# High parts of four outputs in the decay-product buffer, the last gate on VectorE, four outputs ahead of the variance in the last group

**Profiler page.** The page is one execution under the profiler, slowest core; times in us unless marked ns, Lnnn a source line. Parts: engine busy times, 40 slices in busy tenths (PEclk is TensorE's granted clock), DMA queues, the critical chain, the costliest instruction groups (busy, mean ns, idle before and its releaser), DMA issues.

```text
span 1693.7 us, 28918 instructions
## 1 busy us (share of the span) xinstructions
PE 1647.7 (97%) x9960; PEld 1385.1 (82%) x9960; DVE 1364.1 (81%) x2227; ACT 1170.4 (69%) x2448; POOL 996.0 (59%) x740
## 2 busy tenths in 40 slices
PE   6899999999999999999999999999999999999988
PEld 6678888888888887888878888888878888788877
DVE  7779996699848997499975998579983999859984
ACT  3269983699638995389845897379963899449970
POOL 2228881488706884268823787058851688318883
PEclk9999999999999999999999999999999999999999
DMA  3343221322212221223213222033212222123213
GB/s 113 114 142 94 88 58 31 130 82 94 64 65 86 93 85 42 90 86 94 63 39 113 93 82 83 8 125 99 89 51 81 88 82 83 38 100 94 82 51 124
DMA packets 78626, 140.58 MB, mean 83 GB/s; under 512 B 18321, under 2 KB 20369, under 8 KB 77329
## 3 DMA queue, kind: packets, MB, share of 16 engines
q1 hardware_dynamic: 78480, 138.73, 25.4%
HBM read 132.41 MB, written 6.30 MB: 82 GB/s over the span
## 4 chain that ended last, share of the span: by engine, by line
PE 74%; DVE 9%; ACT 5%; issue 5%; POOL 1%; DMA 0%; SPq 0%; POOLq 0%; ACTq 0%; DVEq 0%
PE ps L810 37%; PE ps L832 17%; PE ps L905 5%; PE ps L916 5%; PE ps L894 5%; PE ps L880 3%; ACT lm L1014 2%; DVE acc L1183 2%; DVE ow_r L1269 2%; DVE gT_r L1281 1%; DVE ps L1261 1%; DVE lm L1250 1%; DVE prev L1241 1%; PE ps L819 1%; ACT lm L1024 1%
## 5 line engine op out<-in xcount | busy, mean ns | idle before, releaser
L810 PE MATMUL ps<-xnT_hi,wh 128*128 128x512 f32 x1144 | 471.0, 412 | 5.6 <-PEq L46 5.2
L810 PE MATMUL ps<-xnT_hi,wl 128*128 128x512 f32 x1144 | 450.3, 394 | 0.0
L810 PE MATMUL ps<-xnT_lo,wh 128*128 128x512 f32 x1144 | 448.7, 392 | 0.0
L690 POOL TENSOR_TENSOR xdl<-xdt,sTg 128x512 f32<-128x512 f32 x128 | 161.2, 1259 | 286.8 <-issue 206.0
L1014 ACT ACTIVATE lm<-cb,sTg 128x128 f32<-128x128 f32 x1024 | 325.6, 392 | 0.0
L1183 DVE SCALAR_TENSOR_TENSOR acc<-ps,cpar,acc 128x1023 f32<-128x1023 f32 (+2 forms) x216 | 276.4, 1280 | 47.2 <-ACT acc L996 42.0
L684 POOL TENSOR_TENSOR wl<-wraw,wh 128x512 fp32r<-128x512 f32 x141 | 183.0, 1298 | 147.4 <-ACT wh L989 147.4
L810 PEld LDWEIGHTS ps<-xnT_hi,wl 128*128 128x128 f32 x1144 | 215.5, 188 | 48.1
L810 PEld LDWEIGHTS ps<-xnT_hi,wh 128*128 128x128 f32 x1144 | 216.5, 189 | 45.1 <-issue 7.6
L810 PEld LDWEIGHTS ps<-xnT_lo,wh 128*128 128x128 f32 x1144 | 216.7, 189 | 38.9
L714 POOL TENSOR_TENSOR sqa<-sqa,sqb 128x512 f32<-128x512 f32 x112 | 186.9, 1675 | 92.4 <-ACT sqb L1029 92.4
(11 more groups left out here) (208 smaller groups left out, 3019.7 us busy)
## 6 DMA issues: line engine op xcount, KB each, us to landing
cb<-cum_rows SPq DMA_DIRECT2D x128, 512.0 KB, 3.9
wraw<-wt_in SPq DMA_DIRECT2D x144, 256.0 KB, 3.0
ow<-owt_in SPq DMA_DIRECT2D x8, 2048.0 KB, 7.7
xin<-x_in SPq DMA_DIRECT2D x8, 256.0 KB, 4.9
ffn_factor<-ff SPq DMA_DIRECT2D x8, 256.0 KB, 4.5
xc<-ffn_factor SPq DMA_DIRECT2D x8, 256.0 KB, 2.8
xc<-x_in SPq DMA_DIRECT2D x8, 256.0 KB, 3.0
out<-th SPq DMA_DIRECT2D x8, 256.0 KB, 2.0
```

The source lines that it names most:

```text
L810: mm = pe.matmul(bank(proj_bank(n, h)), wt[:, n % 3, k * P:(k + 1) * P], xt[:, k, sl(h)], start=i == 0, stop=i == 3 * KT - 1)
```

**Old kernel.**

| what | us |
|---|---|
| median of three runs | 1694.77 |
| the profiled execution | 1695.44 |
| its span | 1693.7 |
| TensorE busy with products (PE) | 1647.7 (97%) |
| VectorE busy (DVE) | 1364.1 (81%) |
| ScalarE busy (ACT) | 1170.4 (69%) |
| GpSimd busy (POOL) | 996.0 (59%) |
| PE on the output products, line 832, in the chain that ended last | 17% |

**Reference program.**

```python
y = (y_intra + y_inter) + D * x                        # per group of 1024 channels
g = y * silu(gate)                                     # the gate
var = mean(g * g, axis=-1)                             # over the group's channels
g = g * rsqrt(var + EPS) * norm_w
s = g @ out_w.T                                        # summed over the groups
x = x + s * silu(ffn(xn))                              # the final chunks
```

**Change tried.** High parts of chunks 2, 3, 6 and 7 move from `e2` and `y` to `lm`, the buffer of the decay products, which is free after the last `intra`; the first write to `lm` in a group now waits for all outputs of the group before. ScalarE makes the high parts of chunks 1 to 3 in a row. VectorE makes the low parts of 1 and 2 ahead of the last `combine`, and the last gate itself. On TensorE output 0 goes ahead of the last `inter`. On GpSimd one low part of the output weights and the first gate of the last tile go earlier. After the last group eight bank slots replace four, the variance follows output 3, and VectorE makes the last addition. In the prologue one store of token scalars goes between the last stores of another tensor.

```diff
--- before.py
+++ after.py
@@ -156,10 +156,11 @@
             sp.dma_start(d["cum"], cum[:, :]).then_inc(stored, 16)
             sp.wait_ge(s_da, 5)
             sp.dma_start(d["cdec"].rearrange("c h -> h c"), cdec[:, :], allow_slow_non_contiguous=True).then_inc(stored, 16)
-            sp.wait_ge(s_T, 6)
-            sp.dma_start(d["sT"].rearrange("g p a -> p g a"),
-                         sT[:, :, :, :, :].rearrange("p g a c h -> p g (a c h)")).then_inc(stored, 16)
             for m in range(NC):
+                if m == NC - 1:
+                    sp.wait_ge(s_T, 6)
+                    sp.dma_start(d["sT"].rearrange("g p a -> p g a"),
+                                 sT[:, :, :, :, :].rearrange("p g a c h -> p g (a c h)")).then_inc(stored, 16)
                 sp.wait_ge(s_f2, m + 1)
                 sp.dma_start(d["g2"][m], ff[:, m, :]).then_inc(stored, 16)
 
@@ -488,8 +489,8 @@
         prev = sb("prev", [P, NC - 1, P])
         lm, lm_r = two_types(nc, ctx, "lm", [P, 4, HALF])
         sc, sc_r = two_types(nc, ctx, "sc", [P, L])
-        e2, e2_r = two_types(nc, ctx, "e2", [P, 2, HALF])
-        y, y_r = two_types(nc, ctx, "y", [P, 2, HALF])
+        e2 = sb("e2", [P, 2, HALF])
+        y = sb("y", [P, 2, HALF])
         sqb = sb("sqb", [P, 2, HALF])
         sqa = sb("sqa", [P, L])
         varS = sb("varS", [P, NC])
@@ -562,7 +563,7 @@
             return slice(c * CS, (c + 1) * CS)
 
         OUT_BANKS = (3, 6, 2, 7)
-        LAST_BANKS = (0, 1, 4, 5)
+        LAST_BANKS = (0, 1, 4, 5, 3, 6, 2, 0)
         FRONT = 4
         VAR_BANK = 7
         INTRA_BANK = (6, 2)
@@ -585,7 +586,7 @@
             return ow_r[:, p, :]
 
         def out_bank(m, last):
-            return bank((LAST_BANKS if last else OUT_BANKS)[m % 4])
+            return bank(LAST_BANKS[m] if last else OUT_BANKS[m % 4])
 
         def front_high(m):
             return wh[:, 0, :] if m else gh[:, 0:FRONT * P]
@@ -597,7 +598,7 @@
                 return gh[:, :]
             if m % 4 == 1:
                 return sc_r[:, :]
-            return (e2_r if m % 4 == 2 else y_r)[:, :, :].rearrange("p h t -> p (h t)")
+            return lm_r[:, 2 * (m % 4) - 4:2 * (m % 4) - 2, :].rearrange("p h t -> p (h t)")
 
         def g_low(p, m):
             return gT_r[:, p, chunk(m)]
@@ -697,9 +698,9 @@
                 need(pool, decay, g, 4 * p + 3 + a)
                 did(pool.tensor_tensor(lm[:, 2 + a, :], lm[:, 2 + a, :], sc[:, sl(1)], ALU.mult), m_done_pool)
 
-            def gate(g, p, h, back=0):
-                need(pool, y_done, g, 2 * p + h + 1, back)
-                need(pool, z_done, g, 2 * p + h + 1, back)
+            def gate(g, p, h):
+                need(pool, y_done, g, 2 * p + h + 1)
+                need(pool, z_done, g, 2 * p + h + 1)
                 if p == 0 and h == 0:
                     need(pool, out_made, g, 0)
                 did(pool.tensor_tensor(gT[:, p, sl(h)], y[:, h, :], zb[:, p % 2, sl(h)], ALU.mult), gated)
@@ -733,8 +734,6 @@
                 did(pool.tensor_tensor(rs[:, :], varS[:, :], mhalf[:, :], ALU.pow), rs_made)
 
             def group(g, first, last=False):
-                if not first:
-                    gate(g, NP - 1, 1, 1)
                 if not first:
                     add_sq(g, NP - 1, 0, 1)
                     add_sq(g, NP - 1, 1, 1)
@@ -754,11 +753,13 @@
                     if p:
                         gate(g, p - 1, 1)
                     decayed_scores(g, p, 0)
-                    if p and p + 1 < NP:
-                        add_sq(g, p - 1, 0)
                     decayed_scores(g, p, 1)
                     if p + 1 == NP:
+                        low_out(g, OW_OWN)
+                    if p:
                         add_sq(g, p - 1, 0)
+                    if p + 1 == NP:
+                        gate(g, p, 0)
                     if p:
                         add_sq(g, p - 1, 1)
                     if 7 + 2 * p < tiles(last):
@@ -768,18 +769,15 @@
                     if last and p + 2 == NP:
                         low_front(g, 0)
                         low_front(g, 1)
-                low_out(g, OW_OWN)
-                gate(g, NP - 1, 0)
 
             group(0, True)
             for g in range(1, G - 1):
                 group(g, False)
             group(G - 1, False, True)
-            gate(G, NP - 1, 1, 1)
             add_sq(G, NP - 1, 0, 1)
             add_sq(G, NP - 1, 1, 1)
             norm(G, 1)
-            for m in range(NC):
+            for m in range(NC - 1):
                 pool.wait_ge(fin_mul[0], m + 1)
                 if m >= 2:
                     pool.wait_ge(fin_st[m % 2][0], 16 * (m // 2))
@@ -841,9 +839,10 @@
 
                 g -= back
                 need(pe, g_lo, g, m + 2 if m else 1)
-                if m < 4 and last:
-                    if m >= 2:
-                        need(pe, z_done, g, 2 * NP)
+                if last:
+                    event, k = ((z_done, 2 * NP), (z_done, 2 * NP), (z_done, 2 * NP), (z_done, 2 * NP), (state_step, 13 * NP),
+                                (y_sum, 2 * NP - 1), (y_sum, 2 * NP), (out_added, 1))[m]
+                    need(pe, event, g, k)
                 elif m < 4:
                     event, k = ((state_step, 13 * NP), (y_sum, 2 * NP - 1), (y_sum, 2 * NP), (y_done, 2 * NP))[m]
                     need(pe, event, g, k)
@@ -922,8 +921,8 @@
                     project(g, 1, 1)
                 else:
                     intra(g, NP - 1, 1, 1)
+                    output(g, 0, 1)
                     inter(g, NP - 1, 1, 1)
-                    output(g, 0, 1)
                     output(g, 1, 1)
                     variance(g, 1)
                     output(g, 2, 1)
@@ -973,12 +972,12 @@
                 group(g, False)
             group(G - 1, False, True)
             intra(G, NP - 1, 1, 1)
+            output(G, 0, 1, True)
             inter(G, NP - 1, 1, 1)
-            output(G, 0, 1, True)
-            output(G, 1, 1, True)
-            variance(G, 1)
-            for m in range(2, NC):
+            for m in range(1, NC):
                 output(G, m, 1, True)
+                if m == 3:
+                    variance(G, 1)
 
 
         @block.scalar
@@ -1008,6 +1007,8 @@
             def decays(g, p, h, a):
                 need(act, cum_in[h], g, 16 * (p + 1))
                 need(act, y_intra, g, 2 * p + h - 1)
+                if p == 0:
+                    need(act, out_made, g, 0)
 
                 for c in range(CH):
                     cc = h * CH + c
@@ -1016,8 +1017,6 @@
                 did(i, lag)
 
                 need(act, inter_scaled, g, 2 * p + h - 1)
-                if p == 0:
-                    need(act, out_made, g, 0)
                 rows = slice(a * HP, (a + 1) * HP)
                 did(act.activation(e2[rows, h, :], cb[rows, a, sl(h)], ACT.Exp), e_done)
                 need(act, lag, g, 4 * p + 2 * h + a + 1)
@@ -1060,8 +1059,7 @@
                 need(act, gated, g, 2 * NP - 1 + m // CH, back)
 
                 if m < 4:
-                    event, k = ((y_intra, 2 * NP), (inter_scaled, 2 * NP), (gated, 2 * NP))[m - 1]
-                    need(act, event, g, k, back)
+                    need(act, y_intra, g, 2 * NP, back)
                 else:
                     need(act, out_made, g, m - 3, back)
                 did(act.copy(g_high(m).rearrange("p (k t) -> p k t", k=NP)[:, first:, :], gT[:, first:, chunk(m)]), g_hi)
@@ -1085,19 +1083,17 @@
                     halve_b(g, 1)
                     take(g, 0, 0, 0)
                     take(g, 0, 0, 1)
+                if not first:
+                    for m in range(1, 4):
+                        high_g(g, m, 1)
                 need(act, cpar_in, g, 16)
 
                 did(act.mul(cpar[:, :, :], cpar[:, :, :], 0.5), cpar_half)
                 need(act, cpar_half, g, 1)
-                if not first:
-                    high_g(g, 1, 1)
                 high(g, 3)
                 if not first:
                     square(g, NP - 1, 1, 1)
-                    high_g(g, 2, 1)
                 tanh(g, 0)
-                if not first:
-                    high_g(g, 3, 1)
                 for t in range(1, 3):
                     take(g, t, t, 0)
                     take(g, t, t, 1)
@@ -1139,6 +1135,8 @@
                         square(g, p - 1, 0)
                     if not more:
                         high_first(g, slice(FRONT if last else 0, NP - 1), 2 * NP - 3)
+                        high_out(g, OW_OWN)
+                        high_out(g, OW_OWN + 1)
                     if 7 + 2 * p < tiles(last):
                         high(g, 7 + 2 * p)
                     if more:
@@ -1146,7 +1144,7 @@
                     if p:
                         square(g, p - 1, 1)
                     if not more:
-                        for i in range(OW_OWN, NP):
+                        for i in range(OW_OWN + 2, NP):
                             high_out(g, i)
```

(36 more changed lines are left out.)

**After the run.** New time over old: 0.9908, so faster.

| what | before | after |
|---|---|---|
| median, us (4 runs each) | 1695.03 | 1678.35 (1677.67 to 1680.14) |
| span of the profiled execution, us | 1693.7 | 1676.8 |
| TensorE busy | 1647.7 (97%) | 1640.4 (98%) |
| VectorE busy | 1364.1 (81%) | 1367.4 (82%) |
| GpSimd busy | 996.0 (59%) | 976.7 (58%) |

The ratio of after to before is 0.9908, with a 95% interval of 0.9892 to 0.9923: 16.7 us less. The first score products of each group, which every group has once, show where the 16.9 us of the two spans lie. Those of the first group begin 3.80 us earlier (101.37 and 97.57 us), those of the second 8.34 us (305.63 and 297.29), those of the eighth 15.60 us (1503.02 and 1487.42); behind them the span is 1.3 us shorter. A group's period is 199.57 us before and 198.36 us after, the mean of six.

What follows compares the result with a forecast made beforehand. TensorE, busy 97% of the span, was taken to bound the kernel. Handovers gain 11.5 less 2.5, about 9 us, and the tail 1 us, giving 1685 us, between 1680 and 1691.

Steps and rivals of the forecast that it cites:

- sign: Whole kernel: faster by over 0.3% with chance 0.78, within 0.3% with 0.15, slower with 0.07.
- the seven handovers: Where one group hands over to the next: 11.5 us of TensorE waits go, 2.5 us come, about 9 us gained.
- the tail: After the last group: some of chunk 1's lost time comes back, final chunks may end the kernel; 1 us gained.
- final chunks: Tail: eight chunks through two buffers behind the later variance, refills about 3 us each, may end the kernel instead of TensorE.
- the new order of TensorE: Handovers: the first output, ready earlier, fills the time before the inter product, where 3.5 to 4 us were lost.
- the early copies: Handovers: high parts copied at once, low parts before the combine, so chunk 1 is about ready; about 8.0 us were lost.
- The new wait: Handovers: last gate, squares and variance come later on VectorE; 0.2 to 0.4 us each ahead of the variance.
- Chunk 1 got its clock back: Tail: chunk 1's twelve products took 5.49 us against 2.79 us elsewhere; some of that was to come back.

**Why the prediction was wrong in size and right in sign.**

The kernel became faster, as forecast, by 16.7 us where about 10 were forecast (1685 us from 1694.77 us). The forecast added two terms: about 9 us from the seven handovers between groups, where 11.5 us of TensorE's waits (11.4 in the trace) were to go and 2.5 us of new ones to come, and 1 us from the tail, the outputs and final chunks after the last group. The traces give 8.5 and 1.3 us for these. The step that failed is that the sum has no term for the one hunk outside the groups, the order of the stores at the prologue's end; it was put at nothing, without a reason. That hunk gave about 7 us. With it alone taken back the changed kernel took 1685.68 us, which is what the two terms forecast.

- **The cause of what was missing is the store order, about 7 us of the 16.7; the handovers gave 8.5.** The kernel before with this hunk alone took 1687.79 us against 1694.72 us; the changed kernel with the hunk taken back took 1685.68 us against 1678.35 us. SyncE's stores left in the order of the program. In it a wait for the token scalars, which were made by 72.9 us, stood ahead of eight factor stores, seven of which had their data by 69.9 us. These left in 8.35 us behind it, and the next stage, the first group, began only when the last of them had been issued: TensorE waited 5.20 us. With seven stores ahead of the wait it waits 0.32 us, and the stage begins 5.42 us earlier. The other 1.65 us are 3.3 us at half clock behind a wait of 3.04 us at the first transposes; with the change that wait is 1.41 us, and the clock stays up, which saves half of the 3.3 us. The wait of 5.2 us stood in the page before, in front of its costliest product, at a line that the diff does not touch.
- **The handovers gave 8.5 us, near the 9 forecast, but not simply by the means that were named.** The prediction had the new order of TensorE, output 0 ahead of the inter product, fill the wait there, and the early copies remove the wait for the low part of chunk 1. With TensorE's old order put back, the period of an undisturbed group was the same (198.30 and 198.33 us): the order only moves where some half a microsecond is waited. Even so that kernel took 1681.76 us, 3.4 us more than the changed one; in its profile two of the seven handovers lost 1.6 us each at half clock, which the changed kernel's profile does not have. With VectorE's old order put back as well, two thirds of the gain in the period stayed (0.82 of 1.25 us), and the kernel took 1681.94 us. By the trace what stayed comes mostly from the last gate, which no longer ran on GpSimd beside VectorE's subtraction for chunk 1: this took 1.22 us instead of 2.33, and the wait for it fell from 1.14 to 0.17 us. In that kernel the other moves of GpSimd and ScalarE, and the new room of the high parts, stayed as changed; they were not taken apart, nor was the gate moved alone. The Trainium skill, "SBUF — State Buffer", section "SBUF: two separate sides", says that a VectorE operation with two SBUF inputs and a GpSimd operation that reads SBUF exclude each other for a whole instruction; the trace agrees, as the subtraction of 2.33 us began 0.04 us behind the gate and ended 1.08 us after it.
- **The new wait was placed wrongly, and it is larger.** It was expected at 0.2 to 0.4 us a handover ahead of the variance, 2.5 us in all. In the changed kernel it is 0.49 us ahead of the last product tiles of output 0, which wait for their low part: 3.4 us in all. That the handovers came so near the forecast is in part luck.
- **The tail went as argued.** Chunk 1 got its clock back (twelve products in 2.77 us instead of 5.49). TensorE's last product began 19.5 us earlier than before, 3.9 us of that from the tail, and 2.6 us of these were lost to the final chunks, which start behind the variance: the distance from the last product's end to the end of the kernel grew from 5.4 to 8.0 us. With the variance one output earlier that distance is 4.8 us and the kernel takes 1676.08 us. The full clock does not come each time: in the profile of the changed kernel with the store order taken back, the granted clock was 0.50 over 5.2 us of the tail, around the start of chunk 1.

**What to carry to other kernels.**

Read a diff hunk by hunk and give each its row, also the one in a queue that moves no data faster: here a late wait held back eight stores behind it, and the end of the stage waited until they were issued, 5.2 us after TensorE's work was done. Where a wait recurs, see whether the operation that ends it takes its usual time: moving its neighbour off the other engine may do what a new order seems to do. And when work is put ahead of a step that starts a pipeline of its own, count that pipeline to the end.

**What the runs showed of the hardware.**

TensorE's granted clock fell to its lower level after short waits, and not each time. With TensorE's old order at the handovers, the seven handovers have the same waits within 0.06 us (0.32 us, then 0.17 to 0.23 us ahead of 16 products of one column). In two of them products of 512 columns then started 0.43 us apart instead of 0.23 for some 3.3 us, which cost 1.6 us each time; in five they did not. In the tail, of five kernels with output 0 ahead of the last inter product, four kept the full clock in their profiles, with four waits of 0.72 to 1.11 us there, and one, with waits of 0.24 to 1.10 us, had 0.50 over 1633.9 to 1639.1 us.
